# A two-layer model kernel: encoder streams by pairs, first loads counted apart, score banks opened by the scores, and the first read on 64 columns

## The chip, the cores and the metric

The kernel runs on one core of a Trainium2 chip. Its engines are TensorE (PE, with its weight loads PEld), VectorE (DVE), ScalarE (ACT), GpSimd (POOL) and SyncE (SP), which here issues nearly all DMAs. Each engine works off its own instructions in the order in which they were written, and waits on semaphores. The metric is the device time of one execution in microseconds, as the median of the runs.

## The reference

Two layers; in each the result of a token mixer is multiplied by the silu of a second branch and added to x. What is computed, cut to the part that the change touches:

```
xn = layernorm(x);  x = x + gated_slot_attention(xn) * silu(moe(xn))          # layer 0, 8 batches x 256 tokens
xn = layernorm(x);  s = encoder(xn);  g = silu(local(xn));  x = x + s * g     # layer 1

encoder: x = sqrt(d) * x + pos_emb, then 4 layers of
    h = layernorm(x); x = x + linear_attention(h Wq, h Wk, h Wv) Wo           # 16 heads of 8
    x = x + relu(layernorm(x) W1 + b1) W2 + b2
  and a last layernorm
local: 2 layers of
    q, k, v = shift(x) wqkv; q, k = rotary(l2norm(q)), rotary(l2norm(k))      # 8 heads of 64
    sim = q k^T, masked to the own window of 64 tokens and the one before; x = x + softmax(sim) v wo
    x = x + (a * gelu(g)) w2, with a, g from layernorm(shift(x)) w1
```

All is in float32, except the identity and the masks of the scores (bf16).

## The kernel before

The kernel is two blocks, `layer0` and `layer1`, one after the other. In each, every engine runs several streams, written as Python generators, and a string of letters in TURNS0 or TURNS1 says which stream takes its next step on that engine. So the order on every engine is fixed by hand-set tables, one string for each engine and layer, and a stream's step is what stands between two `yield`s. Engines meet by semaphores; the class `Banks` hands the eight PSUM banks of 128 x 512 floats to jobs in a fixed order and makes PE wait until the last reader of a bank has emptied it.

Layer 0 has the streams n (normalise, one step pair for two batches), g (slot attention, one batch at a time), r (its read-out) and m (router and 17 experts). SyncE first waits for POOL's `init`, which POOL gives after its clearings, the last of them kv_chunks (L766, 128 x 4096 floats), and then issues the two parts of w_fg (L325), the tables, the projections and small weights (L327, all on one count `loads`) and ten loads of expert weights (L329). ScalarE issues the loads of x (L621). PE's stream g and VectorE both begin by waiting for all of `loads`; VectorE then scales w_out (L819) and normalises (L827 to L838). The first transpose is L375, the router is L603, and behind PE's wait for all expert loads.

Layer 1 has the streams s (scores of the local layer: projection L1293, turning q and k L1303, scores L1315 to L1326), m (the rest of the local layer: turning the scores L1342, reading the values L1355 and L1359, output L1394, feed-forward L1411 and L1419), a and b (the encoder) and z (the final sum of a pair of batches); p and i are VectorE's and POOL's opening steps. Work goes by pairs of batches (NP = 4 pairs), and the four encoder layers in LF = 2 rounds of LSTEP = 2 layers. Stream a = enc(0) does the first layer of a round for pairs 0, 1, 2, 3, stream b = enc(1) the second layer, and b's item n waits until a's item n has emptied its last bank (`out2`, L1668), a's item of the second round until b's of the first has (L1670). One item, a pass, has 15 steps on PE: h (L1196), q (L1208), kv0 and kv1 (L1215), mat (L1226), rd (L1236), at (L1196), out (L1247), h2 (L1196), four of the feed-forward (L1257) and two of its second product (L1265). VectorE adds the two results to x_enc (L1716, L1727). Stream a uses banks 0 and 1 and the buffers e0, stream b banks 2 and 3 and e1.

The scores of one batch are made for two tiles t of 128 queries. For each, two banks are opened by a product of identity and mask over the whole bank (L1315), the products of q and k are added (L1321 for t = 0, L1323 for t = 1, there by halves of 64 queries), and the same mask is added once more to close the banks (L1326). The softmax's weights, turned, are then multiplied with the values and a column of ones (65 columns): for t = 0 with all 128 queries as the stationary columns (L1355), for t = 1 in two halves of 64 that see different keys (L1359):

```
if t == 0:
    last = pe.matmul(Ff.tile(job)[:, cols], at_t[:, t, h, :], v3[:, p, 0, h, :], start=True, stop=True)
else:
    for g in range(2):
        rows = slice(WIN * g, WIN * (g + 1))
        last = pe.matmul(Ff.tile(job)[rows, cols], at_t[:, t, h, rows], v3[:, p, 1 + g, h, :], start=True, stop=True)
```

Stream z takes the last layernorm of a pair (VectorE, POOL), multiplies it by the local branch's 1 + tanh and adds x; the store follows (L1176).

## Time and profile before

| | us |
|---|---|
| median of 3 runs (1282.47 to 1285.59) | 1285.56 |
| the profiled execution | 1281.68 |
| its span in the profile | 1279.5 |
| PE busy, share of the span | 1108.2, 87% |
| VectorE busy | 975.5, 76% |
| ScalarE busy | 651.2, 51% |
| POOL busy | 508.0, 40% |

Busy times of PE are modelled at the end of each matmul and run over into the next one, so in a dense stretch what a matmul costs is better read from its start to the next one's start. The profile shows the TensorE clock that was granted as a share of 2.4 GHz; 0.5 is the lower of its two levels, 1.2 GHz. A wait is put down to what ended it last.

### The profile page before, as it was taken

How to read it: one execution, taken by the hardware profiler on the slowest of the kernel's cores; microseconds unless marked ns; L12 is line 12 of the kernel's file. 1: busy time of each engine (PE TensorE's matmuls, PEld its weight loads, DVE VectorE, ACT ScalarE, POOL GpSimd, SP SyncE). 2: the span in 40 equal slices, each digit the busy share in tenths (PEclk: the TensorE clock that was granted, in tenths of full speed). 3: DMA queues.
4: the chain of work that ended last, by engine and by line, in shares of the span. 5: the costliest groups of instructions: out<-in, count | busy, mean ns of one | idle time of the engine just before them, and what ended most of it. 6: DMA issues, size and time to landing. Idle time of an engine off the chain costs nothing.

```text
span 1279.5 us, 26758 instructions
## 1 busy us (share of the span) xinstructions
PE 1108.2 (87%) x10208; PEld 821.9 (64%) x10224; DVE 975.5 (76%) x2240; ACT 651.2 (51%) x1244; POOL 508.0 (40%) x498
## 2 busy tenths in 40 slices
PE   3897999999999999567988998998999999988965
PEld 1676677777777777435656666576666675665653
DVE  2677687878788768577678877877778887979763
ACT  2562646565565564234554564565556545545422
POOL 3230323333233232274534644554355435445221
PEclk9998999999999999768998999999999999989998
DMA  5012000000000000140000000000000000000000
GB/s 164 7 32 81 10 2 22 1 23 5 12 18 6 5 11 1 36 171 9 12 3 11 13 10 12 11 12 11 1 13 11 1 11 11 12 17 20 9 22 16
DMA packets 25420, 27.32 MB, mean 21 GB/s; under 512 B 8480, under 2 KB 20144, under 8 KB 25296
## 3 DMA queue, kind: packets, MB, share of 16 engines
q1 hardware_dynamic: 24864, 24.84, 6.8%
q8 instruction: 83, 1.36, 0.4%
q10 hardware_dynamic: 432, 0.79, 0.2%
q14 instruction: 41, 0.34, 0.1%
HBM read 16.11 MB, written 2.10 MB: 14 GB/s over the span
## 4 chain that ended last, share of the span: by engine, by line
PE 29%; DVE 18%; ACT 4%; issue 3%; DMA 2%; POOL 1%; SPq 0%; POOLq 0%; DVEq 0%; ACTq 0%
PE bank L1293 4%; PE bank L1265 3%; PE bank L1257 2%; DMA l_s<-l_x 2%; PE bank L1411 2%; PE bank L1303 2%; DVE l_sq L1740 2%; PE bank L1419 2%; DVE sim_max L1766 1%; DVE sim L1772 1%; PE bank L1355 1%; DVE l_qk L1748 1%; DVE l_sq L1746 1%; DVE norm L1736 1%; PE bank L1342 1%
## 5 line engine op out<-in xcount | busy, mean ns | idle before, releaser
L810 POOL TENSOR_TENSOR y<-y,part 128x256 f32<-128x256 f32 x128 | 96.0, 750 | 246.3 <-ACT part L728 245.0
L1601 POOL TENSOR_TENSOR l_turned<-l_qk,l_rot 128x256 f32<-128x256 f32 x128 | 108.8, 880 | 99.5 <-ACT l_qk L1478 99.5
L728 ACT ACTIVATE part<-bank,mix 128x128 f32<-128x128 f32 x272 | 84.6, 367 | 92.5 <-PE bank L596 90.5
L1605 POOL TENSOR_TENSOR rnorm<-norm,half_pow 128x16 f32<-128x16 f32 x32 | 106.4, 3324 | 3.2 <-DVE norm L1737 2.2
L1584 POOL TENSOR_TENSOR e_rstd<-e_var,half_pow 128x4 f32<-128x4 f32 x32 | 36.2, 1131 | 165.4 <-DVE e_var L1127 165.3
L1293 PE MATMUL bank<-l_w,l_h 128*128 128x512 f32 x192 | 95.1, 620 | 5.7 <-ACT l_h L1472 5.2
L596 PE MATMUL bank<-w_down_t,hid 128*128 128x128 f32 x544 | 90.1, 291 | 8.0 <-DVE hid L989 7.3
L596 PEld LDWEIGHTS bank<-w_down_t,hid 128*128 128x128 f32 x544 | 76.7, 196 | 27.2 <-issue 17.3
L587 PE MATMUL bank<-xn_t,w_in_t 128*128 128x256 f32 x272 | 85.4, 396 | 0.8 <-issue 0.8
L719 ACT ACTIVATE tanh_g<-bank 128x256 f32<-128x256 f32 x136 | 52.7, 388 | 58.4 <-PE bank L588 49.7
L588 PE MATMUL bank<-xn_t,w_in_t 128*128 128x256 f32 x272 | 82.3, 385 | 0.0
L987 DVE SCALAR_TENSOR_TENSOR hid<-tanh_g,bank 128x256 f32<-128x256 f32 x136 | 56.0, 412 | 23.6 <-ACT tanh_g L719 23.1
L1511 ACT ACTIVATE sim_t<-bank 128x512 f32<-128x512 f32 x64 | 37.3, 595 | 64.5 <-PE bank L1342 64.2
L1257 PE MATMUL bank<-e_h,e_w 128*128 128x512 f32 x128 | 64.5, 617 | 2.5 <-ACT e_h L1458 2.0
L1293 PEld LDWEIGHTS bank<-l_w,l_h 128*128 128x128 f32 x192 | 33.5, 195 | 44.5 <-issue 21.1
L989 DVE TENSOR_TENSOR hid<-hid,bank 128x256 f32<-128x256 f32 x136 | 57.2, 421 | 4.7
L1303 PE MATMUL bank<-layer_tables,l_qk 128*128 128x128 f32 x256 | 38.7, 297 | 25.1 <-DVE l_qk L1748 24.7
L1736 DVE TENSOR_REDUCE norm<-l_sq 128x16 f32<-128x1024 f32 x32 | 38.9, 1216 | 25.8 <-ACT l_sq L1482 25.7
L588 PEld LDWEIGHTS bank<-xn_t,w_in_t 128*128 128x128 f32 x272 | 52.5, 193 | 7.3
L1303 PEld LDWEIGHTS bank<-layer_tables,l_qk 128*128 128x128 f32 x256 | 31.8, 152 | 32.7 <-DVE l_qk L1748 29.9
L1766 DVE TENSOR_REDUCE sim_max<-bank 128x4 f32<-128x512 f32 x64 | 41.1, 685 | 13.7 <-PE bank L1326 13.4
L460 PE MATMUL bank<-kv_chunks,to_mid 64*64 64x128 f32 x1024 | 43.3, 284 | 9.4 <-DVE k_state L899 6.7
(266 smaller groups left out, 2992.8 us busy)
## 6 DMA issues: line engine op xcount, KB each, us to landing
l_v<-l_v SPq DMA_DIRECT2D x32, 130.0 KB, 2.3
e_w<-L_attn_w SPq DMA_DIRECT2D x4, 768.0 KB, 6.8
w_in_t<-L_ffn_w_in SPq DMA_DIRECT2D x4, 512.0 KB, 5.5
kv_chunks<-kv SPq DMA_DIRECT2D x128, 16.0 KB
l_wm<-L_ffn_w SPq DMA_DIRECT2D x2, 789.0 KB, 7.4
l_w<-L_ffn_w SPq DMA_DIRECT2D x2, 768.0 KB, 9.2
w_down_t<-L_ffn_w_down SPq DMA_DIRECT2D x4, 256.0 KB, 5.6
e_row<-L_attn_row SPq DMA_DIRECT2D x2, 512.0 KB, 5.4
```

The lines of the kernel that those rows point to most:

```text
L587: pe.matmul(M.tile(job)[:, 0:T], w_in_t[:, e, 0, :], h, start=True, stop=True)
L588: M.is_filled(pe.matmul(M.tile(job)[:, T:2 * T], w_in_t[:, e, 1, :], h, start=True, stop=True), job)
L596: last = pe.matmul(M.tile(job)[:, t * D:(t + 1) * D], hid[:, n % 2, t * P:(t + 1) * P], w_down_t[:, e, :], start=True, stop=True)
L728: last = act.activation(part[:, n % 2, t, :], M.tile(job)[:, t * D:(t + 1) * D], ACT.Copy, scale=mix[:, p, t, e:e + 1])
L810: ins = pool.tensor_tensor(y[:, p], y[:, p], part[:, n % 2], ALU.add)
L987: dve.scalar_tensor_tensor(hid[:, n % 2, :], tanh_g[:, n % 2, :], 1.0, M.tile(job)[:, 0:T], ALU.add, ALU.mult).then_inc(SM["hid"], 1)
L989: M.is_emptied(dve.tensor_tensor(hid[:, n % 2, :], hid[:, n % 2, :], M.tile(job)[:, T:2 * T], ALU.mult), job)
L1257: bank.is_filled(pe.matmul(bank.tile(job)[:], w1[:, k * P:(k + 1) * P], e["h"][:], start=True, stop=True), job)
L1293: Lo.is_filled(pe.matmul(Lo.tile(job)[:], l_h[:, t * P:(t + 1) * P], l_w[lf][:, a * INNER:(a + 1) * INNER], start=True, stop=True), job)
L1303: last = pe.transpose(Lo.tile(job)[:, j * P:(j + 1) * P], src, ident[:])
L1601: last = pool.tensor_tensor(turned[:, t, hs, to], qk[:, t, hs, src], by, ALU.mult)
L1605: pool.tensor_tensor(rnorm[:, t, :], norm2[:, t, :], half_pow[:], ALU.pow).then_inc(SL["rnorm"], 1)
```

## The change

It has four parts, and new tables of turns for all five engines in both layers.

- First loads: SyncE issues the identity at once, on a count of its own (`ident_load`). POOL signals `fg_clear` right after clearing w_fg, and clears kv_chunks in a step of its own behind `init`, which SyncE's stream g waits for (`chunks_clear`). w_fg, w_q, w_k and w_kv are on the count `first_loads`, the rest on `loads`. PE waits for each before its first use only. VectorE normalises without waiting for a load of weights, and scales w_out in a step of stream r.
- Encoder: stream i does pairs i and 2 + i, both layers of a round one after the other (two items a layer, `depth = n // 2 % LSTEP`, pair `LSTEP * (n % 2) + i`). Each item waits for its own stream's item n - 2 alone, and the final sums wait for items 6 and 7 of both streams.
- Scores: the opening masks are gone; the first products of each bank carry `start=True`.
- First tile's read: it goes by halves of 64 queries as the second does, both with the same values.

```
-                sync.wait_ge(init, 1)
-                for dst, src in fg_pairs:
-                    sync.dma_start(dst, src).then_inc(wide_loads, 16)
+                sync.dma_start(ident, const[0][:, 0:P]).then_inc(ident_load, 16)
+                sync.wait_ge(fg_clear, 1)
+                for dst, src in fg_pairs + first_pairs:
+                    sync.dma_start(dst, src).then_inc(first_loads, 16)
                 for dst, src in pairs:
                     sync.dma_start(dst, src).then_inc(loads, 16)
...
                 def slot_attention():
+                    sync.wait_ge(chunks_clear, 1)
...
                 def slot_attention():
-                    pe.wait_ge(loads, N_LOADS)
-                    pe.wait_ge(wide_loads, N_FG)
+                    pe.wait_ge(ident_load, 16)
...
                 pool.memset(w_fg[:], 0.0)
+                pool.drain().then_inc(fg_clear, 1)
...
-                pool.memset(kv_chunks[:], 0.0)
                 pool.drain().then_inc(init, 1)
                 pool.wait_ge(init, 1)
+
+                def clear():
+                    pool.memset(kv_chunks[:], 0.0)
+                    pool.drain().then_inc(chunks_clear, 1)
+                    yield
...
             def _(dve):
-                dve.wait_ge(loads, N_LOADS)
-                dve.tensor_scalar(w_out[:], w_out[:], norm_w[:], None, ALU.mult).then_inc(scaled, 1)
...
                 def enc(i):
                     e, bank, S = EB[i], En[i], SE[i]
                     for n in range(LF * NP):
-                        lf = n // NP
-                        w = e_w[lf][i]
+                        lf, depth = n // NP, n // 2 % LSTEP
+                        w = e_w[lf][depth]
...
                         if n % NP == 0:
-                            pe.wait_ge(enc1_loaded if i else enc_loaded, (16 if i else N_ENC) * (lf + 1))
+                            pe.wait_ge(enc_loaded, N_ENC * (lf + 1))
+                        if n % NP == 2:
+                            pe.wait_ge(enc1_loaded, 16 * (lf + 1))
...
                             for job in jobs:
                                 Lo.wait_free(pe, job)
-                                pe.matmul(Lo.tile(job)[:], ident_b[:], mask, start=True, stop=False)
...
-                                            pe.matmul(Lo.tile(job)[:, at], q_t[rows, j, 0:P], k_t[rows, j, 0:P], start=False, stop=False)
+                                            pe.matmul(Lo.tile(job)[:, at], q_t[rows, j, 0:P], k_t[rows, j, 0:P], start=(j == 0), stop=False)
...
-                                if t == 0:
-                                    last = pe.matmul(Ff.tile(job)[:, cols], at_t[:, t, h, :], v3[:, p, 0, h, :], start=True, stop=True)
-                                else:
-                                    for g in range(2):
-                                        rows = slice(WIN * g, WIN * (g + 1))
-                                        last = pe.matmul(Ff.tile(job)[rows, cols], at_t[:, t, h, rows], v3[:, p, 1 + g, h, :], start=True, stop=True)
+                                for g in range(2):
+                                    rows, seen = slice(WIN * g, WIN * (g + 1)), 1 + g if t else 0
+                                    last = pe.matmul(Ff.tile(job)[rows, cols], at_t[:, t, h, rows], v3[:, p, seen, h, :], start=True, stop=True)
...
                 def enc(i):
                     e, bank, S = EB[i], En[i], SE[i]
                     step = Chain(dve, S["step"])
                     for n in range(LF * NP):
-                        lf, p = n // NP, n % NP
+                        lf, depth, p = n // NP, n // 2 % LSTEP, LSTEP * (n % 2) + i
                         x = pair(x_enc, p)
-                        if i:
-                            En[0].wait_emptied(dve, (n, "out2"))
-                        elif lf:
-                            En[1].wait_emptied(dve, (n - NP, "out2"))
+                        if n >= 2:
+                            bank.wait_emptied(dve, (n - 2, "out2"))
                         else:
                             dve.wait_ge(SP["x_enc"], p + 1)
...
                 def final():
                     for p in range(NP):
-                        En[1].wait_emptied(dve, (NP + p, "out2"))
+                        En[p % LSTEP].wait_emptied(dve, (LF * NP - 2 + p // LSTEP, "out2"))
...
 TURNS1 = {
     "tensor": (
-        "sssssssssaaassassmmamsmmssssmmssmmassmmassassmmamsaamsssmsmmssmmaaaassmmssasaaasmbmmsbammmssmssssmmabmmbssmms"
+        "ssssssssssssaaasmmbmasbbsssmsmssmbmmassmmmassbsbaasmmbmbsmmssssmmssmamaaaaassmamssbsbbbbsmbmsmbssmmmsssmsabaab"
```

Names in the orders below: `bank<-` is a product into a PSUM bank, with the operands behind the arrow, then the tile and how many stand in a row; the numbers of the lines shift by some between the two kernels. The first place is the start of the program on VectorE, before and after, with the semaphores that are waited for (`loads` is the count of weight loads, `x_loads` that of x).

```order
L819 TENSOR_SCALAR w_out<-w_out,norm_w 128x128 [waits loads]
L827 BN_STATS stats<-x_all 128x6 [waits x_loads0]
L827 BN_STATS stats<-x_all 128x6 x3
L830 BN_AGGR moments<-stats 128x2 [waits n_step]
L830 BN_AGGR moments<-stats 128x2 x3
L832 TENSOR_SCALAR var_eps<-moments 128x4 [waits n_step]
```

```order
L834 BN_STATS stats<-x_all 128x6 [waits x_loads0]
L834 BN_STATS stats<-x_all 128x6 x3
L837 BN_AGGR moments<-stats 128x2 [waits n_step]
L837 BN_AGGR moments<-stats 128x2 x3
L839 TENSOR_SCALAR var_eps<-moments 128x4 [waits n_step]
```

The scaling of w_out stood first and has moved behind the statistics of the second pair of batches.

The second place is PE in layer 1, from the turning of the first batch's q and k on, before and after. The names e0 and e1 are the buffers of the two encoder streams and are left out here as e; the projection, turning and scores are L1293, L1303 and L1315 to L1326 before, L1307, L1317 and L1334 to L1339 after.

```order
L1303 MATMUL bank<-layer_tables,l_qk 128x128 x8
L1215 MATMUL bank<-e_w,e_h 128x256 x2
L1315 MATMUL bank<-window_b,ident_b 128x512 x2
L1321 MATMUL bank<-l_k_t,l_q_t 128x128 x8
L1326 MATMUL bank<-window_b,ident_b 128x512 x2
L1315 MATMUL bank<-window_b,ident_b 128x512 x2
L1323 MATMUL bank<-l_k_t,l_q_t 64x128 x16
L1326 MATMUL bank<-window_b,ident_b 128x512 x2
L1342 MATMUL bank<-layer_tables,sim 128x128 x8
L1226 MATMUL bank<-e_kv 128x129 x4
L1355 MATMUL bank<-l_v,sim_t 128x65 x4
L1283 MATMUL bank<-layer_tables,x_loc 128x128 x2
```

```order
L1339 MATMUL bank<-window_b,ident_b 128x512 x2
L1208 MATMUL bank<-layer_tables,e_n 128x128 x4
L1222 MATMUL bank<-e_h,e_w 128x512
L1229 MATMUL bank<-e_w,e_h 128x256 x2
L1336 MATMUL bank<-l_k_t,l_q_t 64x128 x16
L1339 MATMUL bank<-window_b,ident_b 128x512 x2
L1355 MATMUL bank<-layer_tables,sim 128x128 x8
L1208 MATMUL bank<-layer_tables,e_n 128x128 x4
L1369 MATMUL bank<-l_v,sim_t 64x65 x8
L1229 MATMUL bank<-e_w,e_h 128x256 x2
L1297 MATMUL bank<-layer_tables,x_loc 128x128 x2
L1222 MATMUL bank<-e_h,e_w 128x512
```

The opening masks are gone, the first read is in halves, and the second L1208 of this piece is the first step of stream b (it turns e1_n), which before came in the fourth batch's turns.

The third place is the end of PE's order, with buffer numbers, before and after: from the local layer's turning of its normalised rows on (L1403 before, L1413 after).

```order
L1403 MATMUL bank6<-layer1_tables,l_x2 128x128 x4
L1247 MATMUL bank3<-e_w11,e1_at 128x128 x4
L1411 MATMUL bank7<-l_h2,l_wm1 128x512
L1411 MATMUL bank6<-l_h2,l_wm1 128x512
...
L1419 MATMUL bank7<-l_wm1,sim_t 128x128 x12
L1257 MATMUL bank2<-e1_h,e_w11 128x512
L1257 MATMUL bank3<-e1_h,e_w11 128x512
L1257 MATMUL bank2<-e1_h,e_w11 128x512
L1265 MATMUL bank3<-e_w11,e1_q_exp 128x128
```

```order
L1250 MATMUL bank0<-e0_kv_mat,e0_q_pos 128x144 x2
L1250 MATMUL bank1<-e0_kv_mat,e0_q_pos 128x144 x2
L1355 MATMUL bank7<-layer1_tables,sim 128x128 x4
L1240 MATMUL bank3<-e1_kv1 128x129 x4
...
L1279 MATMUL bank3<-e_w11,e1_at 128x128
L1421 MATMUL bank7<-l_h2,l_wm1 128x512
L1421 MATMUL bank6<-l_h2,l_wm1 85x512
L1429 MATMUL bank7<-l_wm1,sim_t 128x128 x12
```

Before, the encoder's second product (L1265) of stream b stands last, and the local layer's (L1419) ahead of it. After, the first four rows stand right behind the last score mask, and the local layer's last product is the last of all, behind both encoder streams.

## Rows read from the trace of the kernel before

**Rows 1.** The page: the chain that ended last, share of the span by engine.

```profile
PE 29%; DVE 18%; ACT 4%; issue 3%; DMA 2%; POOL 1%; SPq 0%; POOLq 0%; DVEq 0%; ACTq 0%
```

**Rows 2.** Windows: stretch; its us; PE, PEld, DVE, ACT, POOL busy; clock; DMA.

```profile
24.40:527.40 503.00, 463.24 (x5710) 365.38 (x5724) 392.85 (x829) 282.03 (x676) 153.71 (x185) 0.98 0.06 16
527.40:545.80 18.40, 1.87 (x7) 1.21 (x6) 6.37 (x25) 0.38 (x1) 6.20 (x15) 0.54 0.25 83
545.80:581.00 35.20, 22.31 (x100) 12.57 (x101) 27.97 (x74) 12.06 (x19) 22.43 (x19) 0.69 0.35 132
581.00:697.00 116.00, 96.92 (x679) 68.36 (x678) 84.90 (x182) 55.92 (x88) 51.74 (x41) 0.90 0.04 9
697.00:1212.00 515.00, 476.29 (x3403) 339.71 (x3402) 424.15 (x1000) 280.47 (x433) 252.24 (x208) 0.98 0.05 11
1212.00:1268.00 56.00, 43.29 (x304) 31.88 (x303) 30.30 (x93) 17.59 (x27) 11.13 (x12) 0.94 0.04 12
```

**Rows 3.** Timeline, first 25 us: start, duration, engine, line, operation, [idle before <-what ended it].

```profile
0.72 1.34 ACTq L621 DMA_DIRECT2D x_all<-L_attn_x  x3
...
1.58 3.52 POOL L766 MEMSET kv_chunks<- 128x4096 f32 x1
5.17 0.40 SPq L325 DMA_DIRECT2D w_fg<-L_attn_Wf  x1
...
11.75 0.43 SPq L329 DMA_DIRECT2D w_in_t<-L_ffn_w_in  x1
...
14.12 0.29 DVE L819 TENSOR_SCALAR w_out<-w_out,norm_w 128x128 f32<-128x128 f32 x1 [14.12 <-DMA route_bias<-L_ffn_expert_bias]
14.32 0.87 DVE L827 BATCH_NORM_STATS2 stats<-x_all 128x6 f32<-128x128 f32 x4
...
18.27 0.66 PE L375 MATMUL bank<-tables,xn 128*128 128x128 f32 x2 [18.27 <-DVE xn L838]
...
24.63 0.51 PE L603 MATMUL bank<-gate_t,xn_t 128*128 128x16 f32 x4
```

**Rows 4.** DMA traffic of 20 to 30 us in 40 slices, GB/s.

```profile
GB/s 393 475 385 410 356 397 383 299 176 35 0 0 0 0 0 0 0 0 0 0 0 0 0 0 0 0 0 0 0 0 49 16 0 45 21 0 49 16 0 49
```

**Rows 5.** PE's groups by line and form: count, busy and mean, idle before.

```profile
L1315 PE MATMUL bank<-window_b,ident_b 128*128 128x512 bf16 x64 | 21.7, 403 | 5.4 <-DVE sim L1772 4.8
```

**Rows 6.** Timeline of PE, two pieces of the last score tiles.

```profile
1202.09 1.00 PE L1355 MATMUL bank<-l_v,sim_t 128*128 128x65 f32 x8
...
1202.93 0.59 PE L1315 MATMUL bank<-window_b,ident_b 128*128 128x512 bf16 x2
...
1204.55 0.60 PE L1326 MATMUL bank<-window_b,ident_b 128*128 128x512 bf16 x2
...
1204.99 2.92 PE L1257 MATMUL bank<-e_h,e_w 128*128 128x512 f32 x6
...
1211.89 0.61 PE L1326 MATMUL bank<-window_b,ident_b 128*128 128x512 bf16 x2
...
1212.43 0.69 PE L1359 MATMUL bank<-l_v,sim_t 128*64 128x65 f32 x16
...
1213.05 0.49 PE L1265 MATMUL bank<-e_w,e_q_exp 128*128 128x128 f32 x2
```

**Rows 7.** Waits of DVE, one row: us in total, times, longest us.

```profile
DVE x_enc L1727 <- PE bank L1265: 20.5, 7, 8.6
```

**Rows 8.** Timeline of the last 62 us, sums of encoder and local layer, last product.

```profile
1218.13 0.69 DVE L1727 TENSOR_TENSOR x_enc<-bank,e_xb 128x512 f32<-128x512 f32 x1 [1.72 <-PE bank L1265]
...
1259.82 0.69 DVE L1817 TENSOR_TENSOR x_loc<-bank,l_xb 128x512 f32<-128x512 f32 x1 [3.10 <-PE bank L1419]
1260.55 0.63 ACT L1537 ACTIVATE z_t<-x_loc 128x512 f32<-128x512 f32 x1 [3.05 <-DVE x_loc L1817]
...
1267.65 0.69 DVE L1727 TENSOR_TENSOR x_enc<-bank,e_xb 128x512 f32<-128x512 f32 x1 [7.13 <-PE bank L1265]
...
1276.00 0.69 DVE L1835 SCALAR_TENSOR_TENSOR x_enc<-z_t,x_enc 128x512 f32<-128x512 f32 x1
```

117 lines of the change are left out of this document (62 added, 55 removed).

## The prediction

> **What bounds the kernel now.** I read the chain that ended last first: its shares come to 57% of the span (it can be followed through layer 1 only), half of that over TensorE and a third over VectorE [rows 1]. So no engine bounds alone there. Then the stages, as windows of busy time [rows 2]: layer 0 (24.4 to 527.4) keeps PE busy 463 of 503 us; the seam (527.4 to 545.8) has it idle; layer 1 opens with PE busy 22.3 of 35.2 and then 96.9 of 116, at a granted clock of 0.69 and 0.90; from 697 to 1212 it is busy 476 of 515 us, VectorE 424, clock 0.98; then comes a tail, 43.3 of 56. So PE is nearly full in the middle and badly filled at three places: the first 24.6 us of the program [rows 3], the first 150 us of layer 1, and its end. The change works on all three and takes work from PE in the middle. The longest thing VectorE waits for in the encoder is the sum of the last product of a pass, 20.5 us in 7 waits [rows 7]; one such sum is what stream b waits for before each pair, since it begins a pair only when stream a has ended it.
>
> **Start of the program.** Today SyncE waits for the clearing of kv_chunks (1.58 to 5.10) and issues its first load at 5.17; 14 issues later, at 11.75, come the expert weights; VectorE can't normalise before route_bias has landed at 14.12; the first transpose is at 18.27 and the first router matmul (L603, which needs the loads of all experts) at 24.63 [rows 3]. The expert loads end at 22.5: in the 40 slices of 0.25 us from 20 on, ten show traffic [rows 4]. After the change only the clearing of w_fg stands before the loads. SyncE should issue the identity at about 0.7 and the next from about 1.2; with 0.47 us an issue (6.58 us over 14) the expert loads begin at 7.8, 4.0 us sooner. They took 22.5 - 11.75 = 10.75 us from first issue, near 400 GB/s [rows 4], so they end at 18.5. VectorE needs only x, issued at 0.72 by ScalarE's queue: the x loads now share the transfer engines with the first weights, so I let VectorE begin at 4.5 (an estimate; up to 8 it would cost nothing) and not at 14.3. The chain from there to the router (24.63 - 14.3 = 10.3 us) then reaches it at 14.8. What is late next is therefore the experts' landing: 18.5 against 24.6, **-6.1 us**. Bounds: -4.0, the shift of the issues alone, if landing stretches because the x loads now compete; -9.8 if the experts came first. The moved clearing (3.5 us on POOL) lies before the first rstd, which POOL gets from VectorE at about 6; it costs nothing, and 1 us if VectorE were there at 4. The scaling of w_out now stands between two steps of VectorE's first rows and waits for `loads`, issued by 7.8, landed by about 10.5, before the tanh that the next step needs (13): nothing. If that load were late, VectorE's whole queue would stand behind it.
>
> **Layer 0 behind the start.** Same work, another order. I count -1.5 us: the last expert's matmuls now stand between the read-out's steps, where today far and read follow each other and PE waits. As the table is all new, -6 to +6.
>
> **Masks.** One opening pair goes per score tile: 32 pairs (64 matmuls [rows 5]). A closing pair, the same two matmuls, takes 0.44 us from start to next start (1204.55 to 1204.99 [rows 6]): 32 x 0.44 = 14.1 us of PE. The closing mask stays, and scores start the bank themselves at no cost. VectorE waits for the closing one, so nothing else moves.
>
> **First tile's read.** Today 8 matmuls of 128 columns in 0.84 us (1202.09 to 1202.93). The second tile's form, 16 matmuls of 64 columns, takes 0.62 (1212.43 to 1213.05) and the mask pair ahead of it 0.54, not 0.44 [rows 6]: 0.10 us goes when PE passes from whole columns to halves. So 0.72 against 0.84, 32 times: 3.8 us. Bounds: 7.0 without the passing, and below nothing if the halves didn't run side by side (a rival).
> The Trainium skill (TensorEngine Tiling (Array Packing), Key Properties) says that changing the tiling mode drains TensorE; the 0.10 us agrees. Its Instruction Overhead section says not to take a tiling factor from a dimension that is already small, which speaks against this edit, as 65 columns stream; by it the sum would lose these 3.8 us, and the row with 0.62 us speaks for the edit all the same.
>
> Together 17.9 us of PE less. What of it lies on the path? From 697 to 1212 PE is busy 92% [rows 2], but half of the chain's time is on other engines [rows 1]. Ends: 9 us (half) and 17.9 us (all). I take **-15**, nearer the busy share, because the idle pieces are short and lie between PE's own steps.
>
> **Encoder streams by pairs.** Work, tiles and instructions stay: 8 passes in each stream. Stream b's first transpose stands on PE now in the second batch, before e0's attention, where today it has to wait for a whole pass of a. From 545.8 to 697 PE was busy 119 of 151 us, so 32 us were free, and the low clock took more [rows 2]. The first steps of b's pass can now stand there. It is not all gain: VectorE was busy 113 of these 151 us and the scores wait for its rotation. Ends 0 and -16 (half of the idle time); I take **-5**, nearer nothing, for VectorE's sake.
> At the end: b's last pass begins at 1218.13 and its last sum at 1267.65, 49.5 us; then the final sum takes 11.9 us to 1279.5 [rows 8]. From the last mask of the scores (1211.89 [rows 6]) that is 67.6 us. In the new order the last passes have done 5 and 4 of their 15 steps on PE by that mask, and PE's last work is the feed-forward of the local layer. Its own chain from that mask to the sum in x_loc took 47.9 us (to 1259.82), with most of one pass interleaved; now it is the later parts of two. Behind its start come 0.69 (sum), 0.63 (tanh), 2 x 0.69 and, from L1835 on, 3.5 us [rows 8]: 6.2 in place of 11.9. So 54.1 against 67.6; I take **-12**, as two final pairs now share VectorE and POOL. Ends: -3 if the two half passes hold up the feed-forward, -16.
> The second weight of the step (enc1_loaded) is needed only from item 2 and lands long before.
>
> **Sum.** -6.1 - 1.5 - 15 - 5 - 12 = -39.6. The profiled execution's own time is 1281.68 us, 3.9 below the median of the runs (1285.56). 1281.7 - 39.6 = 1242.1; beside the median, 1246.
>
> **Rivals.**
> 1. *VectorE takes over*. It works 424 of the 515 us in the middle [rows 2] and loses nothing. If its queue and the chains through it hold the pace, the removal gives 9, the opening 0, the end 5, the start 6: -20, 1266 (1258 to 1274). For it: half of the chain is not PE. Against: PE is the fuller engine by 52 us of 515. Chance 0.20.
> 2. *It fills better than I allow*: start -6, removal -18, opening -15, end -16: -55, 1231. For it: the low clock of the opening. 0.12.
> 3. *Slower: lock-step passes.* Both streams now reach the same step of their passes together. Where VectorE's fixed order has a sum of b behind one of a, it waits for PE's last product twice; such a wait costs 2.9 us today (20.5 in 7 [rows 7]). At one more wait in each of the 16 passes that is 46 us: 1246 + 46 = 1292. It decides from 14 such waits on. Against it: in the new order the two sums stand apart by a read or a product in most passes. 0.04.
> 4. *The halves run one after the other*: 16 matmuls at 0.105 us (0.84 / 8) are 1.68 us, 0.84 more, 32 times 27 us: -39.6 + 3.2 + 23 = -13, 1272. The 0.62 us row speaks against it. 0.02.
> 5. *The clock*: with less to do PE has more gaps. Were it granted 0.90 in the middle, as from 581 to 697, and not 0.98 [rows 2], 476 us of work would take some 36 us more: 1282. 0.02.
>
> **Chances and range.** The forecast as above, 1246 (1237 to 1257): 0.60. 1230 to 1268 holds it, two thirds of rival 1 and half of rival 2, some 0.8. A measurement of this kernel can tell about 0.3% (3.9 us) from no change: faster 0.94, same 0.02, slower 0.04.
>
> **What would show it.** Router's first matmul at 18 to 19 us (at 14.8 if the experts were early; over 20 if their landing stretched). No bf16 pair before the scores, 32 pairs in all, and first reads with 0.6 to 0.7 us from start to next start. PE busy over 85% from 36 us into layer 1, clock near 1.0. The middle with PE's share at 0.90 or more: if it falls to 0.88 with VectorE over 0.87, rival 1. From the last closing mask to the end 52 to 58 us. I am wrong if layer 0 alone moves by over 6 us, or if the middle gives back what the ends gain.

## The result and the profile after

The kernel after takes 1245.09 us (median of 4 runs, 1238.89 to 1248.49) against 1284.32 for the kernel before on the same chip (4 runs, 1282.47 to 1285.59): ratio 0.969, 95% interval 0.966 to 0.973. The forecast was 1246. The profiled execution is the shortest of the four, 1238.89 us with a span of 1236.6, and the one of before is 2.6 us under its median, so the two profiles differ by 42.8 us where the medians differ by 39.2.

**Windows of after**, cut at the events that cut [rows 2]: layer 0, seam, opening in two pieces, middle, tail. Columns: stretch; its us; busy time of PE, its weight loads, VectorE, ScalarE, POOL; granted clock; DMA share; GB/s.

```profile
19.00:515.70 496.70, 465.46 (x5716) 364.03 (x5718) 389.94 (x826) 281.37 (x671) 147.42 (x180) 0.97 0.06 16
515.70:534.10 18.40, 2.77 (x20) 1.92 (x17) 5.57 (x22) 1.42 (x4) 7.80 (x16) 0.54 0.24 84
534.10:569.30 35.20, 19.86 (x95) 11.46 (x96) 30.35 (x89) 11.49 (x18) 25.17 (x21) 0.66 0.35 132
569.30:680.50 111.20, 98.10 (x768) 69.27 (x768) 93.92 (x198) 61.01 (x95) 56.07 (x43) 0.97 0.04 9
680.50:1180.00 499.50, 452.08 (x3539) 322.54 (x3534) 413.29 (x959) 272.50 (x424) 252.47 (x201) 0.98 0.04 10
1180.00:1232.00 52.00, 39.81 (x282) 29.44 (x280) 38.20 (x122) 17.97 (x26) 19.07 (x18) 0.95 0.10 29
```

The middle went from 515 to 499.5 us, with PE at 0.905 of it (before 0.925). The chain that ended last [rows 1] now leans less on PE:

```profile
PE 24%; DVE 20%; ACT 4%; issue 4%; DMA 2%; POOL 2%; SPq 0%; DVEq 0%; ACTq 0%; POOLq 0%
```

**The start**, to be laid beside [rows 3]: start, duration, engine, line, operation, and the idle time before it with what ended it.

```profile
0.72 0.40 SPq L322 DMA_DIRECT2D tables<-tables  x1
...
4.25 0.87 DVE L834 BATCH_NORM_STATS2 stats<-x_all 128x6 f32<-128x128 f32 x4 [4.25 <-DMA x_all<-L_attn_x]
...
7.81 0.43 SPq L329 DMA_DIRECT2D w_in_t<-L_ffn_w_in  x1
...
8.13 0.66 PE L375 MATMUL bank<-tables,xn 128*128 128x128 f32 x2 [8.13 <-DVE xn L845]
...
10.35 0.29 DVE L934 TENSOR_SCALAR w_out<-w_out,norm_w 128x128 f32<-128x128 f32 x1 [0.96 <-DMA route_bias<-L_ffn_expert_bias]
...
13.52 1.91 PE L394 MATMUL bank<-w_kv,xn_t 128*128 128x256 f32 x4
...
19.09 1.00 PE L607 MATMUL bank<-gate_t,xn_t 128*128 128x16 f32 x4 [3.66 <-issue]
```

The experts' loads begin at 7.81, VectorE at 4.25, and the router stands at 19.09 against 24.63. PE had nothing to do for 3.66 us ahead of it. The page calls that "issue", but what stands there in the code is the wait for all expert loads, and the traffic of 10 to 20 us, in 40 slices of 0.25 us, ends just before (35 slices show it, to 18.75):

```profile
GB/s 246 393 360 336 385 377 434 393 434 393 344 393 401 377 442 418 418 385 426 418 361 418 410 434 451 426 418 377 385 377 406 348 260 139 27 0 49 16 0 57
```

**Masks and read.** PE's groups by form: one group of 64 bf16 products is left (before: two, [rows 5]), and all reads are halves.

```profile
L1369 PE MATMUL bank<-l_v,sim_t 128*64 128x65 f32 x1024 | 42.5, 229 | 0.6 <-ACT sim_t L1521 0.3 <-DVE l_o L1796 0.2
L1339 PE MATMUL bank<-window_b,ident_b 128*128 128x512 bf16 x64 | 20.6, 406 | 0.0
```

PE's timeline on the last tiles, as in [rows 6], a first tile's read (1166.68) and the last score tile:

```profile
1166.68 0.69 PE L1369 MATMUL bank<-l_v,sim_t 128*64 128x65 f32 x16
1167.30 1.12 PE L1222 MATMUL bank<-e_h,e_w 128*128 128x512 f32 x2
...
1181.29 0.60 PE L1355 MATMUL bank<-layer_tables,sim 128*128 128x128 f32 x4
1181.73 1.06 PE L1240 MATMUL bank<-e_kv 128*128 128x129 f32 x8
1182.62 0.60 PE L1355 MATMUL bank<-layer_tables,sim 128*128 128x128 f32 x4
1183.15 0.69 PE L1369 MATMUL bank<-l_v,sim_t 128*64 128x65 f32 x16
```

The read takes 0.62 us. Four transposes of the softmax's weights take 0.44 us when a whole-column product follows (1181.29 to 1181.73) and 0.53 when halves follow (1182.62 to 1183.15): the 0.1 us for the passing that the sum had. Together 0.72 for 0.84. The Trainium skill says that a change of the mode drains TensorE (TensorEngine Tiling (Array Packing), Key Properties); the 0.09 us agrees. The rule of the Trainium skill against taking a tiling factor from a dimension that is already small (TensorEngine Tiling (Array Packing), Instruction Overhead) did not decide here: the factor is taken from the 128 queries, not from the 65 columns that stream, and by this row the split paid. The prediction had read the rule as speaking against it.

**VectorE's wait** for the last product of a pass, as in [rows 7] (us in total, times, longest us): it didn't grow.

```profile
DVE x_enc L1735 <- PE bank L1279: 19.6, 7, 7.3
```

**The end**, after [rows 8]. The last mask stands at 1179.87, so from it to the end of the span are 56.7 us (before 67.6).

```profile
1221.06 0.69 DVE L1735 TENSOR_TENSOR x_enc<-bank,e_xb 128x512 f32<-128x512 f32 x1 [0.95 <-PE bank L1279]
...
1229.68 0.69 DVE L1825 TENSOR_TENSOR x_loc<-bank,l_xb 128x512 f32<-128x512 f32 x1 [0.57 <-PE bank L1429]
1231.07 1.27 DVE L1839 SCALAR_TENSOR_TENSOR z_t<-z_t,x_loc 128x512 f32<-128x512 f32 x1 [0.70 <-ACT z_t L1547]
1232.38 0.69 DVE L1841 TENSOR_TENSOR z_t<-z_t,z_n 128x512 f32<-128x512 f32 x1
```

The encoder's last sum is in at 1221.06 and the local layer's at 1229.68: the local layer's feed-forward ends last, as forecast.

### The profile page after: what moved, and what is told of

Same layout as the page of the kernel before. It is cut to its first block, busy times and chain, and to the rows that moved or that the text cites. A ratio compares the mean times of both kernels' runs of the same rounds, so it can differ in the third digit from the quotient of the medians.

```text
span 1236.6 us, 27201 instructions
## 1 busy us (share of the span) xinstructions
PE 1083.6 (88%) x10416; PEld 801.8 (65%) x10416; DVE 978.6 (79%) x2240; ACT 649.0 (52%) x1244; POOL 518.4 (42%) x498
## 4 chain that ended last, share of the span: by engine, by line
PE 24%; DVE 20%; ACT 4%; issue 4%; DMA 2%; POOL 2%; SPq 0%; DVEq 0%; ACTq 0%; POOLq 0%
PE bank L1307 4%; PE bank L1279 3%; DMA l_s<-l_x 2%; PE bank L1421 2%; DVE l_sq L1754 2%; DVE e_n L1143 2%; PE bank L1271 2%; DVE l_sq L1748 2%; DVE l_qk L1756 1%; PE bank L1429 1%; DVE norm L1744 1%; PE bank L1317 1%; PE bank L1369 1%; DVE sim_max L1774 1%; DVE sim L1780 1%
## 5 line engine op out<-in xcount | busy, mean ns | idle before, releaser
L1611 POOL TENSOR_TENSOR l_turned<-l_qk,l_rot 128x256 f32<-128x256 f32 x128 | 120.6, 972 | 81.2 <-ACT l_qk L1488 81.2
L1307 PE MATMUL bank<-l_w,l_h 128*128 128x512 f32 x192 | 96.8, 633 | 4.8 <-ACT l_h L1482 4.2
L999 DVE SCALAR_TENSOR_TENSOR hid<-tanh_g,bank 128x256 f32<-128x256 f32 x136 | 55.8, 410 | 25.5 <-ACT tanh_g L723 25.2
L1317 PE MATMUL bank<-layer_tables,l_qk 128*128 128x128 f32 x256 | 38.9, 299 | 30.5 <-DVE l_qk L1756 30.0
L1143 DVE TENSOR_SCALAR e_n<-x_enc,e_mom,e_rstd 128x128 f32<-128x128 f32 x128 | 59.5, 526 | 7.6 <-POOL e_rstd L1594 7.4
L1271 PE MATMUL bank<-e_h,e_w 128*128 128x512 f32 x128 | 61.7, 601 | 1.5 <-ACT e_h L1468 1.4
L1307 PEld LDWEIGHTS bank<-l_w,l_h 128*128 128x128 f32 x192 | 33.6, 198 | 42.9 <-issue 19.3
L1317 PEld LDWEIGHTS bank<-layer_tables,l_qk 128*128 128x128 f32 x256 | 31.7, 152 | 38.8 <-DVE l_qk L1756 36.7
L1488 ACT ACTIVATE l_qk<-bank 128x512 f32<-128x512 f32 x64 | 37.9, 596 | 35.7 <-PE bank L1307 35.4
```

What stands on the lines that cost most here:

```text
L1143: last = dve.tensor_scalar(dst[:, t, :], x[:, t, :], mom[:, t, 0:1], rstd[:, t:t + 1], ALU.subtract, ALU.mult)
L1271: bank.is_filled(pe.matmul(bank.tile(job)[:], w1[:, k * P:(k + 1) * P], e["h"][:], start=True, stop=True), job)
L1307: Lo.is_filled(pe.matmul(Lo.tile(job)[:], l_h[:, t * P:(t + 1) * P], l_w[lf][:, a * INNER:(a + 1) * INNER], start=True, stop=True), job)
L1317: last = pe.transpose(Lo.tile(job)[:, j * P:(j + 1) * P], src, ident[:])
L1611: last = pool.tensor_tensor(turned[:, t, hs, to], qk[:, t, hs, src], by, ALU.mult)
```

## The experiments

To compare kernels I cut each trace at four events: the router's first matmul; VectorE's first statistics of layer 1; the half-column score products of the 4th and of the 16th batch. The two local layers make 16 batches in layer 1, and the middle is the stretch from the 4th to the 16th. Kernels with the same layer 1 give the middle within 3 us of each other, the opening only within 6; that is the scatter by which single rows of the table have to be read. All times in the table are us from one profiled execution of each kernel.

The ratios are to the kernel before as it ran beside each group: median 1284.72 us for e1 to e4, 1283.05 for e5 to e8, 1283.39 for e9 to e12. Differences from the kernel after come from different comparisons, and its four runs lie 9.6 us apart, so they are good to a few us only.

| kernel | router | router to layer 1 | opening | middle | 16th to end | layer 1 |
|---|---|---|---|---|---|---|
| before | 24.6 | 517.3 | 152.9 | 516.0 | 68.6 | 737.6 |
| e1_loads_only | 19.5 | 521.4 | 153.4 | 518.8 | 68.7 | 740.9 |
| e2_layer0_new | 19.1 | 514.3 | 148.1 | 518.4 | 68.7 | 735.2 |
| e3_layer1_new | 25.4 | 519.4 | 147.8 | 501.9 | 58.7 | 708.3 |
| after | 19.1 | 511.1 | 148.1 | 500.5 | 57.8 | 706.4 |
| e4_work_only | 25.3 | 521.7 | 155.0 | 508.2 | 69.6 | 732.8 |
| e5_work_back | 19.1 | 515.5 | 151.5 | 509.6 | 58.8 | 719.8 |
| e6_masks_back | 19.6 | 516.6 | 151.2 | 509.6 | 57.7 | 718.4 |
| e7_masks_three | 19.7 | 515.8 | 154.3 | 525.1 | 59.6 | 739.1 |
| e8_read_whole | 19.3 | 517.8 | 151.9 | 504.7 | 57.7 | 714.3 |
| e9_expert_counts | 15.2 | 511.3 | 150.2 | 500.5 | 58.8 | 709.5 |
| e10_counts_tail | 15.2 | 511.0 | 150.4 | 500.1 | 57.7 | 708.3 |
| e11_division_old_turns | 25.2 | 521.2 | 150.4 | 520.4 | 82.8 | 753.6 |
| e12_vector_less | 19.1 | 512.8 | 146.5 | 490.6 | 58.2 | 695.3 |

### e1, e2, e3: the layers apart

e1 takes the new first loads with the old turns of layer 0 (one turn added for the clearing and one for the scaling), and layer 1 of before:

```
     "gpsimd": (
-        "nnggmmmmmmmmmmmmgmgn
+        "cnnggmmmmmmmmmmmmgmgn
...
     "vector": (
-        "nnnggmmmmmmgggmg
+        "nnnrggmmmmmmgggmg
```

> The kernel before with the new first loads alone (the old turns of both layers; the clearing of kv_chunks and the scaling of w_out get their new steps at the places they have in the changed kernel). Theory A (each part gives its own share): the router comes at 19.1 instead of 24.6 and the whole program is shorter by the same 5.5 us, ratio 0.9957; the further 6.2 us that layer 0 gained belong to its new table. Rival B (the start is worth more than its first wait, because the first batches then run into other gaps): layer 0 gains 9 to 12 us with the old table too, ratio about 0.991.

Measured: 1280.42 us, ratio 0.998 (0.996 to 1.000), so -4.3 us by medians and -2.7 by the ratio, for a router that stands 5.1 us sooner (19.49). In the two profiles layer 1 begins only 1.0 us sooner (540.92 against 541.93). So a part of the start's gain reaches the end with the old turns, and the interval goes from nothing to the whole; rival B, that it is worth more than itself, is out.

e2 takes the whole new layer 0, its table too, and layer 1 of before:

```
 TURNS0 = {
     "sync": (
-        "ggrgrggrgrrgrgrr"),
+        "ggrgrgrgrgrgrgrr"),
     "tensor": (
-        "ggggmmggmmmgggmmggmmgmmgmgmmgmgmmmmggm
+        "ggggmmggmmmgggmmgmgmmgmgmgmmgmgmmmmggm
...
```

> Layer 0 of the changed kernel with its tables, layer 1 of the kernel before. Theory A: layer 1 begins 11.7 us sooner and the end moves by the same, 1272.6, ratio 0.991. Rival B (layer 1 loses or gains by what layer 0 leaves, its prefetches for instance): a difference of over 4 us from that.

Measured: 1273.16 us, ratio 0.994 (0.991 to 0.996), so -11.6 us by medians, as theory A had it, and -8.2 by the ratio. It is 7 us below e1, which differs only in layer 0's turns. From the router to layer 1 it takes 514.3 against 521.4.

e3 is the reverse, the new layer 1 behind the old layer 0:

```
 TURNS1 = {
...
     "tensor": (
-        "sssssssssaaassassmmamsmm
+        "ssssssssssssaaasmmbmasbb
...
```

> Layer 0 of the kernel before, layer 1 of the changed one. Theory A: the 31 us that layer 1 gained in the profile, 1253 us, ratio 0.976, with the same three shares: about 5 up to the fourth batch's scores, 15 in the middle, 11 behind the last scores. Rival B: as the four timed runs of the changed kernel lie 10 us apart and its profiled run was the fastest of them, the gain of layer 1 is nearer 26 us (0.980).

Measured: 1254.50 us, ratio 0.977 (0.974 to 0.981), so -30.2 us, nearer theory A. With e2's -11.6 that makes -41.8, against -39.2 for the kernel after (by the ratios -37.4 against -39.4): the layers add up within the scatter.

### e4 and e5: the removed work and the new order, apart

e4 drops the opening masks and reads by halves, in the old order and with the old streams. e5 is the kernel after with both put back:

```
                             for job in jobs:
                                 Lo.wait_free(pe, job)
+                                pe.matmul(Lo.tile(job)[:], ident_b[:], mask, start=True, stop=False)
...
-                                            pe.matmul(Lo.tile(job)[:, at], q_t[rows, j, 0:P], k_t[rows, j, 0:P], start=(j == 0), stop=False)
+                                            pe.matmul(Lo.tile(job)[:, at], q_t[rows, j, 0:P], k_t[rows, j, 0:P], start=False, stop=False)
...
+                                if t == 0:
+                                    last = pe.matmul(Ff.tile(job)[:, cols], at_t[:, t, h, :], v3[:, p, 0, h, :], start=True, stop=True)
```

> The kernel before without the opening masks and with the first tile's read on 64 columns; streams, loads and all turns as before. Theory A (the work taken from PE counts for itself, whatever the order): 17.9 us less on PE, -12 to -16 us, ratio about 0.989. Rival C (the order decides): in the old order the waits on VectorE and the encoder's chain hold the pace, so the same work taken away gives at most 5 us, ratio 0.996 or more, and the 31 us of layer 1 are the new division's and table's.

> The changed kernel with the opening masks and the whole-column first read put back, in the new streams and turns. Theory A: 17.9 us more on PE, +12 to +16 us on the changed kernel, ratio to before about 0.981. Rival C (the order decides): +5 us or less, ratio 0.974 or less.

Measured: e4 1277.75 us, ratio 0.996 (0.994 to 0.998); e5 1256.46 us, ratio 0.980 (0.977 to 0.982). The windows of opening, middle and tail, of before, then of e5, then of after:

```profile
541.93:694.86 152.93, 117.08 (x737) 79.16 (x737) 113.41 (x259) 67.96 (x105) 77.09 (x65) 0.84 0.14 46
694.86:1210.86 516.00, 477.29 (x3410) 340.51 (x3409) 426.25 (x1009) 279.36 (x431) 252.24 (x208) 0.98 0.05 11
1210.86:1279.50 68.64, 44.43 (x337) 32.85 (x336) 35.16 (x109) 18.73 (x28) 15.05 (x15) 0.88 0.06 18
```

```profile
534.66:686.12 151.46, 121.74 (x774) 83.01 (x775) 124.93 (x291) 72.67 (x113) 85.13 (x69) 0.88 0.14 47
686.12:1195.72 509.60, 465.44 (x3409) 336.03 (x3408) 413.75 (x960) 272.09 (x425) 252.79 (x201) 0.98 0.04 10
1195.72:1254.50 58.78, 42.71 (x299) 32.28 (x298) 40.25 (x127) 18.66 (x27) 19.10 (x18) 0.90 0.10 30
```

```profile
530.22:678.32 148.10, 115.78 (x806) 79.15 (x806) 124.25 (x290) 71.84 (x112) 85.04 (x69) 0.88 0.14 48
678.32:1178.83 500.51, 453.09 (x3553) 323.14 (x3553) 413.66 (x961) 272.16 (x426) 252.47 (x201) 0.98 0.04 10
1178.83:1236.60 57.77, 40.98 (x314) 30.41 (x314) 41.10 (x128) 18.98 (x27) 19.07 (x18) 0.92 0.11 30
```

Two things are in these rows. First, e5 and after differ in the middle by 12.35 us of PE's busy time and by 9.1 us of the stretch: the removed work counted for three quarters. Second, before and e5 do the same work in layer 1, but the middle of e5 holds 49 VectorE instructions and 12.5 us of VectorE fewer, and 11.9 us of PE fewer. They stand in the opening (259 to 291 instructions) and in the tail (109 to 127), and neither is longer for it. Counted by their names, the encoder's own VectorE instructions go from 88 to 124 in the opening and from 532 to 490 in the middle. So the new order pulls encoder steps out of the middle, where both engines are loaded, into the ends, most of them into the opening. On PE it is an exchange: 92 of the encoder's matmuls leave the middle and 92 of the local layer come in, 56 of these from the tail (218 to 162).

In the old order the removed work seems to be worth less. Over all of layer 1, e4 has 732.8 against 737.9 (the mean of before, e1 and e2): -5, and the medians say -5 to -7. In the new order it is 719.8 to 708.1 (the mean of after, e3, e9 and e10): -11.7, and the medians say -11.4 (the ratios -13). That is near the lower end of theory A for e5, and for e4 near the 5 us of rival C. Most of the difference is in the opening, which I can't measure within 3 us (e4's 155.0 is the longest of all kernels here). In the middle it is -9.5 in the old order (517.7 to 508.2) and -9 in the new. The granted clock of the whole execution bears on it too: at 0.951 and 0.952 e4's runs (1276.9 to 1278.2) lie 7 to 10 us below those of before (1284.9 to 1286.5), and the medians show less because e4 more often had a lower clock. So whether the order changes the price of the removed work is not shown.

### e6, e7, e8: the masks and the read by themselves

e6 puts back the opening mask alone (the first line below), e7 puts three in its place (all three), and e8 puts back the whole-column read alone, as in e5:

```
+                                pe.matmul(Lo.tile(job)[:], ident_b[:], mask, start=True, stop=False)
+                                pe.matmul(Lo.tile(job)[:], ident_b[:], mask, start=False, stop=False)
+                                pe.matmul(Lo.tile(job)[:], ident_b[:], mask, start=False, stop=False)
```

> The changed kernel with the opening masks alone put back: 32 pairs at 0.44 us, 14.1 us of PE. Theory A: +10 to +13 us, ratio to before about 0.978. Rival C: +4 or less.

> The changed kernel with three opening masks in each bank (the mask is added three times more than needed; the sums stay far below any score): 96 pairs more than the changed kernel, 42.2 us of PE. Theory A: the price of a mask pair on the path is nearly constant, 0.8 to 0.9 of its 0.44 us, so +34 to +38 us, ratio to before 0.996 to 1.0, and two thirds of it beyond the kernel with one opening mask. Rival D (the first is cheap, since it lies in a wait of PE for a bank, and the further ones cost in full): the step from none to one is under half of the mean step from one to three.

> The changed kernel with the first tile's read on all 128 columns again: 0.84 us instead of 0.72 from start to next start, 32 times, 3.8 us of PE. Theory A: +3 us, ratio to before about 0.972, to be read in the trace rather than in the time: the read before a change of tiling 0.84, and in the changed kernel 0.62 plus 0.10 in the instruction ahead of it. Rival E (the passing between whole and half columns costs on both sides or stalls more often in the new order): no loss, or a gain, from going back.

Measured: e6 1257.87 us, ratio 0.981 (0.978 to 0.984); e7 1275.52, ratio 0.995 (0.992 to 0.998); e8 1250.89, ratio 0.975 (0.972 to 0.978); above the kernel after that is 12.8, 30.4 and 5.8 us. The middle holds 24 of the 32 tiles, so one mask pair on each is 10.6 us of PE there. The first pair cost 9.1 us of the stretch (509.6 against 500.5), two more cost 15.5 for 21.1. That is 0.86 and 0.73 of PE's time, at the same granted clock of 0.98; with the scatter of 3 us the first is 0.6 to 1.1, the second 0.6 to 0.9. So the price is about constant, a little below the 0.8 to 0.9 of theory A for e7, and rival D (the first pair cheap) is out. The whole read added 4.2 us to the middle for 2.9 by its price, and on top of the masks nothing, since e5 and e6 have the same middle. Both lie within a scatter as large as the price, so what the read is worth by itself isn't settled; that it is no gain to go back (rival E) is, with 5.8 us by medians.

### e12: the same on VectorE

e12 leaves VectorE half of one product a tile, so that the keys stay unnormalised and unrotated; PE has the same work.

```
-dve.tensor_tensor(qk[:, t], sq[:, t], rnorm[:, t, :].unsqueeze(2).to_broadcast([P, 2 * FH, FDH]), ALU.mult)
+dve.tensor_tensor(qk[:, t, 0:FH], sq[:, t, 0:FH], rnorm[:, t, 0:FH].unsqueeze(2).to_broadcast([P, FH, FDH]), ALU.mult)
```

> The kernel after, with VectorE's multiplication by the norms (line 1756, 128x1024) done for the query half alone (128x512), so that the keys are left unnormalised and unrotated: VectorE has 32 times about 0.69 us less to do, 22 us in layer 1, 16.5 of them in the middle; PE has the same work. It is the counterpart to the masks, which took 14.1 us from PE. Theory A (the chain alternates between the two, 24% of the span on PE and 20% on VectorE): a microsecond of VectorE counts nearly as much as one of PE: middle -6 to -9, in all -9 to -12, ratio to the kernel before about 0.961. Theory B (PE alone sets the pace, with 90% of the middle): within 3 us of the kernel after, 0.968. Theory C (VectorE sets it, the prediction's first rival): the whole 16 in the middle and 20 in all, 0.954.

Measured: 1231.72 us, ratio 0.961 (0.958 to 0.964), 13.4 us below the kernel after by medians, 9.5 by the spans of the profiles (1227.1 against 1236.6), 11.1 in layer 1 alone. VectorE's group of that line, in after and in e12:

```profile
L1756 DVE TENSOR_TENSOR l_qk<-l_sq,rnorm 128x1024 f32<-128x1024 f32 x32 | 44.5, 1390 | 2.2 <-POOL rnorm L1615 1.2
```

```profile
L1756 DVE TENSOR_TENSOR l_qk<-l_sq,rnorm 128x512 f32<-128x512 f32 x32 | 28.4, 887 | 2.2 <-POOL rnorm L1615 1.2
```

The saving was 0.50 us each and not the 0.69 that I had put down: 12.1 us in the middle, which became 9.9 us shorter, 0.82 of VectorE's time. But the middle of e12 also had a higher granted clock:

```profile
678.29:1168.91 490.62, 447.39 (x3554) 320.48 (x3553) 402.14 (x961) 271.31 (x426) 246.26 (x201) 0.99 0.04 10
```

With the same matmuls PE was busy 447.4 us there, and 453.1 in after at 0.98. These 5.7 us can be a part of the 9.9. Runs at about the same clock over the whole execution are a check: at 0.952 e12 took 1237.19 and at 0.951 after took 1248.49, 11.3 apart; at 0.955 and 0.956 they are 6 to 9 apart (1232.93 against 1238.89 and 1242.01). Of the 16.1 us taken from VectorE in layer 1 that is 0.4 to 0.7. So a microsecond of VectorE is worth 0.4 to 0.8, beside the 0.73 to 0.86 of PE's. Theory B (PE alone sets the pace) fell all the same, and C (VectorE alone) too, since e6 and e7 show that PE's microseconds count. Neither engine bounds the middle alone.

### e11: the division without the new order

e11 divides the streams by pairs in the tables of before. The final sums (z) of pairs 1 to 3 are the last turns of each engine, since their pairs are ready later there; the end of VectorE's string stands for all:

```
-                        lf = n // NP
-                        w = e_w[lf][i]
+                        lf, depth = n // NP, n // 2 % LSTEP
+                        w = e_w[lf][depth]
...
     "vector": (
...
-        bbmbmbbbmmmmbzzz"),
+        bbmbmbbbmmmmbzzzzzzzzz"),
```

> The kernel before, with the encoder streams divided by pairs as the only edit (masks, read and first loads as before), in the tables of before. There the final sums of pairs 1 to 3 could not stand where they stood, since their pairs are ready later now: they are the last turns of all engines. So the tail is longer under every theory, by two chains of stats, normalisation and three products, some 16 us; only the opening and the middle of layer 1 are to be read. Theory 1 (the 8 us that the middle gained beside the removed work come from the division itself: a pass waits for its own stream alone): from the fourth batch's scores to the last 509 us, against 516 to 519 before. Theory 2 (they come from the new order of turns): 515 to 520. The start of layer 1 to the fourth scores: 153 in both, since stream b begins at the same turn.

Measured: 1298.59 us, ratio 1.012 (1.010 to 1.015), with the long tail that was foreseen (82.8 us, +14.2). Its opening and middle:

```profile
546.43:696.81 150.38, 113.44 (x737) 76.15 (x737) 113.36 (x259) 67.91 (x105) 77.36 (x65) 0.87 0.14 47
696.81:1217.17 520.36, 478.28 (x3410) 341.58 (x3409) 421.60 (x993) 278.15 (x429) 248.04 (x205) 0.98 0.04 10
```

The opening holds the same 259 VectorE instructions as before, and the middle is no shorter. The division by itself is worth nothing there (theory 2). By the code it makes the new order possible: stream b may stand early because it no longer waits for stream a. Whether the tail could be had without the division wasn't tried.

### e9 and e10: two further steps

e9 splits the one count of the expert loads into five, so that PE waits only for the experts that come next:

```
-                    sync.dma_start(dst, src).then_inc(expert_loads, 16)
+                for k, (dst, src) in enumerate(expert_pairs):
+                    sync.dma_start(dst, src).then_inc(expert_loads[k // 2], 16)
...
+                            if b == 0 and e % 4 == 0:
+                                pe.wait_ge(expert_loads[e // 4], 32)
```

e10 adds another order of the last turns, the local feed-forward ahead of the encoder's last products:

```
-        "mmmmmmabaaababbabmammbmmbmmm"        (tensor)
+        "mmmmmmabaaababbabmammmmbmmbm"
...
-        "mzmmazzmbmzmzzmz"                    (vector)
+        "mzmmazzmzmmbzmzz"
```

> The kernel after, with one change at the start: the ten expert loads are on five counts instead of one, and PE waits, ahead of experts 0, 4, 8, 12 and 16 of the first batch, for the two loads that carry them, instead of for all ten ahead of the router. In the kernel after the slot attention's first projections are done at about 15.4 us, PE then stands for 3.7 us and has the router at 19.1. Theory (only the experts' landing is late): the router at 14.8 to 15.5, and the 3.7 to 4 us reach the end: 1241 us, ratio to the kernel before 0.966. Rival (something else of the first 20 us is as late, such as the other loads or VectorE's first rows): the router moves, layer 1's begin does not; 1245, ratio 0.969.

> e9_expert_counts, and in addition six turns of PE's last eleven and VectorE's last ten in another order: the local layer's feed-forward goes g0, g1, g2, a0, then one step of the encoder's second product, a1, a2, the other step, and the last product, where the kernel after has an encoder step ahead of g2, ahead of a1 and between; VectorE takes a1 and a2 ahead of stream b's last sum, and the sum in x_loc ahead of the last normalisation. Theory (the feed-forward of the local layer ends the tail, and two encoder steps of 1.78 us stand in its way on PE): the last product starts 2.9 us sooner, and from the last mask to the end 54 us instead of 56.7: 2.5 to 3 us below e9_expert_counts. Rival (the chain of the last encoder pair is as late): its sum is put off by 1.6 us, and the end stays within 1 us of e9_expert_counts.

Measured in one comparison: e9 1237.88 us (5 runs, 1232.86 to 1241.16), ratio 0.964 (0.961 to 0.966); e10 1237.04 (1235.95 to 1241.19), ratio 0.964 (0.962 to 0.967). PE's start in e9:

```profile
13.51 1.91 PE L395 MATMUL bank<-w_kv,xn_t 128*128 128x256 f32 x4
15.21 0.87 PE L609 MATMUL bank<-gate_t,xn_t 128*128 128x16 f32 x4
15.92 1.08 PE L593 MATMUL bank<-xn_t,w_in_t 128*128 128x256 f32 x2
```

The wait is gone, and layer 1 begins at 526.54 against 530.22 in after: 3.7 of the router's 3.9 us arrive there. By medians e9 is 7 us below the kernel after, in another comparison; the intervals of the two ratios just touch (0.961 to 0.966 and 0.966 to 0.973), and the spans of the two profiles are 1236.0 and 1236.6. So what reaches the end, between nothing and 7 us, isn't settled. Against the kernel before it is the full 3.6%.

e10 has the last product (L1431) 2.5 us sooner than e9 and the sum in x_loc 4.2 us sooner (1225.42 against 1229.59; 1.6 us of it because the product's 24 matmuls took 4.54 us in e9, where the granted clock was 0.62 over 1225 to 1229.5, and 2.92 in e10 at 1.00), yet the span is only 1.5 us shorter and the medians are not told apart. VectorE's last rows in e10 say why:

```profile
1222.25 0.68 DVE L1737 TENSOR_TENSOR x_enc<-bank,e_xb 128x512 f32<-128x512 f32 x1
...
1225.42 0.69 DVE L1827 TENSOR_TENSOR x_loc<-bank,l_xb 128x512 f32<-128x512 f32 x1 [0.97 <-PE bank L1431]
1226.03 1.11 DVE L1145 TENSOR_SCALAR z_n<-x_enc,g_mom,g_rstd 128x128 f32<-128x128 f32 x4
1227.06 0.69 DVE L1841 SCALAR_TENSOR_TENSOR z_t<-z_t,x_loc 128x512 f32<-128x512 f32 x1
1230.31 0.69 DVE L1843 TENSOR_TENSOR z_t<-z_t,z_n 128x512 f32<-128x512 f32 x1 [2.56 <-POOL z_n L1645]
```

The encoder's last sum now comes later (1222.25 against 1220.47), and behind it stand the statistics, POOL's power, the normalisation and POOL's two products. VectorE waits 2.56 us for POOL's z_n where in the kernel after it waited for ScalarE's tanh. Theory and rival both held in part: the feed-forward did end the tail, and the encoder's chain was only 0.6 us behind (in e9 POOL's z_n ends at 1231.20, and VectorE uses it at 1231.79).

## Why the prediction was right

The number was right within 1 us, with luck: the sum was right because errors of opposite sign met, 4.5 us too little for layer 0 and 3.5 too much for the removed work, and because what the encoder's new order gave came to the sum of its two terms, though not where they stood. By its steps:

- **Start, -6.1.** Measured -5.5 in the two profiles (24.63 to 19.09), with the cause as named: the experts' landing, in the traffic's last slices, 18.5 to 18.75 (18.5 worked out). VectorE began at 4.25 (estimate 4.5). The router missed the 18 to 19 that I gave by 0.1. What the sum didn't have is the pace behind the wait: TensorE was at its lower clock there, and by the ninth expert product the 5.5 us were 3.6 (30.28 before, 26.65 after; the section on the hardware has the rows).
- **Layer 0 behind the start, -1.5.** Mis-sized. Kernels with the old table take 517.3 to 521.7 from the router to layer 1 (before, e1, e3, e4, e11; mean 520.2), those with the new one 511.0 to 517.8 (nine kernels; mean 514.0): -6. The last router matmul to layer 1 gives some 2 to 3 of it (67.3 us before, 64.1 after), the first two batches the rest (router of the first to that of the third batch: 160.9 and 167.2 in before and e1, 159.6 and 161.0 in after and e2). I had set "over 6 us" as the mark at which I would be wrong there, and the two profiles differ by 6.2. How much of it is waits and how much the clock, which dips in these batches in every kernel, stays open.
- **Masks and read, -15.** Mis-sized the other way: -11.4 by the medians of e5 and after (-13 by the ratios), -11.7 by layer 1's stages. I took the removed time nearly whole, because PE is busy 92% of the middle. e12 shows the flaw: a microsecond off VectorE is worth 0.4 to 0.8 there and one off PE 0.73 to 0.86, so the chain passes through both. The step that failed is the choice between the ends (9 and 17.9), for which I used one engine's busy share.
- **Encoder streams, -5 and -12.** Together right: e5 has all the old work in the new order, and its layer 1 is 18.1 us shorter than the mean of those of before (719.8 against 737.9). The tail gave -10 (68.7 to 58.4), with the local feed-forward last and 56.7 us from the last mask (52 to 58 forecast). The place of the rest was wrong: the opening gave 0 to 2 (e5's 151.5 against a mean of 151.5 in before, e1 and e2; 150.2 against 152.4 over all profiles with the new and the old layer 1, e11 aside), and the middle gave 8, for which the sum had no term, since the steps that moved into the opening were taken from the middle. The shorter middle (516.0 to 500.5) looked like the masks' whole price and is half theirs.
- **Rivals.** VectorE taking over (1) would have shown PE at 0.88 or less and VectorE over 0.87 of the middle: they are at 0.905 and 0.826. It is half true all the same, in that VectorE's time counts. Lock-step passes (3): VectorE's waits for a pass's last product are 19.6 us in 7, not 23 times 2.9. Halves one after another (4): 0.62 us. The clock (5): 0.98 in the middle; its price was worked out too low, since 476 x 0.98 / 0.90 is 42 us more and not 36.

With the measured sizes the sum is -5.5 - 6 - 11.5 - 18 = -41, against -39.2 by medians and -42.8 between the profiled executions.

## What to carry to other kernels

Where two engines are both above 80% busy, ask what a microsecond is worth on each; here it was 0.7 to 0.9 on PE (with the scatter 0.6 to 1.1) and 0.4 to 0.8 on VectorE, and the busiest engine's share would have said more for one and nothing for the other. Compare runs at the same granted clock before you give a difference of a few microseconds to the edit. A change that frees an order (streams that don't wait for each other) is worth what is then moved out of the loaded stretch into the idle ends; it alone gave nothing, with new turns it gave 18 us. And when one count covers many loads, split it by first use: five counts for the expert weights let layer 1 begin 3.7 us sooner for no work.

## What the runs showed of the hardware

- TensorE was at its lower clock behind the wait at the router in every kernel that had the wait, but the clock column shows it in two of them only. Over 20 to 25 us it reads 0.50 (1.2 GHz) for after and e5 and 1.00 for e1, e2, e6, e7, e8 and e12. The durations decide: the same two matmuls take 1.06 us in after and in e2, and 0.59 in before and in e9, which have no such wait. The windows of 20 to 25 us, of after and then of e2 (columns as above, the clock is the third number from the end), and the two matmuls in after, e2, before and e9:

```profile
20.00:25.00 5.00, 5.00 (x16) 2.92 (x16) 3.21 (x17) 1.55 (x4) 0.00 (x0) 0.50 0.12 23
```

```profile
20.00:25.00 5.00, 5.00 (x16) 2.92 (x17) 3.22 (x17) 1.52 (x4) 0.00 (x0) 1.00 0.12 23
```

```profile
20.93 1.06 PE L592 MATMUL bank<-xn_t,w_in_t 128*128 128x256 f32 x2
```

```profile
20.97 1.06 PE L592 MATMUL bank<-xn_t,w_in_t 128*128 128x256 f32 x2
```

```profile
25.51 0.59 PE L588 MATMUL bank<-xn_t,w_in_t 128*128 128x256 f32 x2
```

```profile
16.84 0.59 PE L594 MATMUL bank<-xn_t,w_in_t 128*128 128x256 f32 x2
```

  From the router to the eighth expert product it is 6.28 us in after, 3.21 in before and 3.97 in e9. So PE's idle 3.66 us cost more than themselves, and in the first 25 us a reading of 1.00 has to be checked against durations.
- Half the elements is nearly half the time on VectorE, but the mean hides it, because the time depends on what POOL does. The product of 128x1024 takes 1.22 to 1.23 us in 19 of its 32 executions, that of 128x512 0.69 in 18, so 0.53 for 512 columns. The others take 0.40 us more at either size (13 of 1.63 to 1.65 us; 13 of 1.10, and one of 1.64). They are the ones that began while POOL had 0.54 us or more of a product of 128x256 or 128x512 still to do; beside POOL's power on 128x4 or 128x16, or with POOL idle, none was long. So the means of 1.390 and 0.887 mix two cases.
- The transfers of x and of the first weights now go side by side. The two loads of w_fg, 8 KB each, took 4.0 and 4.2 us from issue to landing beside x, and 1.6 us without it before; x wasn't later for it (median 3.8 us, before 4.2). It cost nothing, since PE needs w_fg at 10.61 first. The full slices of the expert loads show 336 to 451 GB/s, with all landed 10.9 us after the first issue (10.75 before).
